# A two-layer graph network with relation messages on one core: sorted groups gathered with node blocks stationary, and dense layers multiplied in one orientation

### What is the reference?

```python
def mean(x):                                   # _weighted_neighbor_mean
    agg = segment_sum(x[dst] * w[:, None], src, N)
    return agg / maximum(segment_sum(w, src, N), 1e-12)[:, None]
def sage(x, W, b):                             # dense layer
    return relu(concatenate([x, mean(x)], axis=1) @ W.T + b)
h = sage(sage(x, W1, b1), W2, b2)
x = layernorm(x + h / maximum(norm(h, axis=1), 1e-12))
coef = w_comp[etype]                           # E x 8
msg = sum_b (x[src] @ weight[b]) * coef[:, b][:, None] * edge_weight1
x = layernorm(x + relu(segment_sum(msg, dst, N) + bias_param))
```

### Which lines change?

It changes two things. In the last part 256 instead of 192 tiles are sorted by source, padded to 280 and taken four in a group; the number of groups stays 70, and the steps fall from 86 to 82, the indirect fetches from 1376 to 1312, while the scattered records grow from 192 to 256 transfers. In a group the node blocks of X are now the stationary operand and the 0/1 matrix of all four tiles (512 columns) the moving one: 7 products in place of 21. Their result is transposed, so ScalarE copies it, TensorE turns it back in four transposes (a new `turn` unit), and ScalarE copies that. In the dense layers only the transposed product is made, two products of up to 512 columns for a chunk, the bias comes in with ScalarE's Relu, and the form with nodes on partitions is made by one transpose for each block, three row blocks later (`turned`). In layer 2 the squares and the residual read PSUM. Buffers move to make room, and groups are spread differently over the steps.

```diff
@@ constants
-REGION = 192
+REGION = 256
 CLASSES = 7
 CLASS_BLOCKS = NBLK // CLASSES
-CLASS_TILES = 30
-PER = 3
+CLASS_TILES = 40
+PER = 4
 GROUPS = CLASSES * CLASS_TILES // PER
 GROUP_CLASS = CLASS_TILES // PER
 SLOTS = CLASSES * CLASS_TILES * P
 PAD_RUN = SLOTS // P
 WIDE = 44
 WIDE_BASIS = BASES * WIDE
-HEAD2_MAX = 2 * 512 - WIDE
-GROUP_AT = {1 + q + q // 10: q for q in range(GROUPS)}
+HEAD2_MAX = 3 * 512 - WIDE
+GROUP_AT = {1 + q + q // 24: q for q in range(GROUPS)}
...
-OUT_ORDER = list(range(2, 11)) + [0, 1, 11, 12]
-OUT_AT = [(OUT_TILES * (c + 1) + LATEST - REGION) // RING - 1 for c in range(2, 11)] + [79, 81, STEPS - 2, STEPS - 1]
+OUT_ORDER = list(range(3, 11)) + [0, 1, 2, 11, 12]
+OUT_AT = [(OUT_TILES * (c + 1) + LATEST - REGION) // RING - 1 for c in range(3, 11)] + [74, 75, 77, STEPS - 2, STEPS - 1]
 
 UNITS = []
 for step in range(STEPS):
     parts = [("tile", q) for q in range(4)]
     if step in GROUP_AT:
-        parts[3:3] = [("wide", 0), ("wide", 1)]
-        parts.append(("wide", 2))
+        parts = [("tile", 0), ("tile", 1), ("turn", 0), ("tile", 2), ("wide", 0), ("wide", 1), ("tile", 3), ("wide", 2), ("wide", 3)]
...
@@ buffers
+        ST2 = [t.rearrange("p (k e) -> p k e", e=PER * P) for t in (h1_flat[:, 0:CLASS_BLOCKS * PER * P], cut(13824, CLASS_BLOCKS * PER * P))]
+        GT = [cut(18672 + j * PER * P, PER * P) for j in range(2)]
+        G2 = [cut(19840 + j * PER * D, PER * D).rearrange("p (t c) -> p t c", c=D) for j in range(2)]
+        HR2 = [h1_flat[:, 3584 + j * 512:4096 + j * 512] for j in range(2)]
+        HY2 = [h1_flat[:, 4608 + j * 512:5120 + j * 512] for j in range(2)]
...
+        def turned_bank(c):
+            return 3 if c >= len(PASS_CHUNKS[0]) and c % 2 else 7
...
@@ ScalarE: layer 1
+                act.wait_ge(s_hT, c + 1)
+                nc.scalar.activation(XT[:, cols(at, nb)], bank(7, n), ACT.Relu, bias=bcol[:, 0:1]).then_inc(s_h1T, 1)
                 act.wait_ge(s_node, c + 1)
                 if c == PASS_CHUNKS[1][0]:
                     act.wait_ge(s_pos, 1)
-                nc.scalar.activation(H1[:, at:at + nb, :].rearrange("p a b -> p (a b)"), bank(b, n), ACT.Relu).then_inc(s_h1, 1)
-                act.wait_ge(s_hT, c + 1)
-                nc.scalar.activation(XT[:, cols(at, nb)], bank(7, n), ACT.Relu, bias=bcol[:, 0:1]).then_inc(s_h1T, 1)
+                nc.scalar.activation(H1[:, at:at + nb, :].rearrange("p a b -> p (a b)"), bank(b, n), ACT.Copy).then_inc(s_h1, 1)
...
@@ ScalarE: layer 2
+            def hidden(c):
+                n, h = CHUNKS[c][1] * P, c % 2
+                act.wait_ge(s_hT, len(CHUNKS) + c + 1)
+                if c >= 2:
+                    act.wait_ge(s_node, len(CHUNKS) + c - 1)
+                nc.scalar.activation(HR[h][:, 0:n], bank(turned_bank(c), n), ACT.Relu, bias=bcol[:, 2:3]).then_inc(s_relu, 1)
+            def squares(c):
+                at, nb, b = CHUNKS[c]
+                h = c % 2
                 act.wait_ge(s_node, len(CHUNKS) + c + 1)
-                if c >= 2:
-                    act.wait_ge(s_y, c - 1)
-                nc.scalar.activation(HR[h][:, 0:n], bank(b, n), ACT.Relu).then_inc(s_relu, 1)
-                act.wait_ge(s_relu, c + 1)
-                act.sem_inc(s_go_act, 1)
                 for j in range(nb):
-                    nc.scalar.activation(SQ[:, j * P:(j + 1) * P], HR[h][:, j * P:(j + 1) * P], ACT.Square,
-                                         accum_out=st[:, h, 0, j:j + 1]).then_inc(s_sq, 1)
+                    nc.scalar.activation(SQ[:, j * P:(j + 1) * P], bank(b, P, j * P), ACT.Square, accum_out=st[:, h, 0, j:j + 1]).then_inc(s_sq, 1)
                 act.wait_ge(s_sq, at + nb)
                 nc.scalar.activation(st[:, h, 1, 0:nb], st[:, h, 0, 0:nb], ACT.Sqrt).then_inc(s_nrm, 1)
+            def deviation(c):
+                nb, h = CHUNKS[c][1], c % 2
                 act.wait_ge(s_var, c + 1)
                 nc.scalar.activation(st[:, h, 3, 0:nb], mv[:, h, 0:nb, 1], ACT.Sqrt, bias=eps_ln[:, 0:1]).then_inc(s_std, 1)
-                if c == PASS_CHUNKS[0][-1]:
+            for p in range(4):
+                hidden(PASS_CHUNKS[p][0])
+                for c in PASS_CHUNKS[p]:
+                    if c + 1 in PASS_CHUNKS[p]:
+                        hidden(c + 1)
+                    squares(c)
+                    if c - 1 in PASS_CHUNKS[p]:
+                        deviation(c - 1)
+                deviation(PASS_CHUNKS[p][-1])
...
@@ ScalarE: groups
+                    elif kind == "turn":
+                        nc.scalar.activation(G2[q % 2].rearrange("p t c -> p (t c)"), bank(n % 2), ACT.Copy).then_inc(s_uc, 1)
...
-                        nc.scalar.activation(G2[q % 2].rearrange("p t c -> p (t c)"), bank(2, PER * D), ACT.Copy).then_inc(s_gc, 1)
+                        nc.scalar.activation(GT[q % 2], bank(2), ACT.Copy).then_inc(s_gc, 1)
...
@@ TensorE: layers
             def linear(l, c):
                 at, nb, b = CHUNKS[c]
+                n = nb * P
                 pe.wait_ge(s_ng, l * len(CHUNKS) + c + 1)
+                to = 7
                 if l:
+                    to = turned_bank(c)
                     pe.wait_ge(s_h1T, len(CHUNKS))
+                    if c == len(PASS_CHUNKS[0]):
+                        pe.wait_ge(s_sortcp, 4)
+                    if c > len(PASS_CHUNKS[0]) + 1:
+                        pe.wait_ge(s_relu, c - 1)
+                    elif to == 7 and c:
+                        pe.wait_ge(s_relu, c)
+                nc.tensor.matmul(bank(to, n), WT_sb[:, 2 * l, :], XT[:, cols(at, nb)], start=True, stop=False)
+                nc.tensor.matmul(bank(to, n), WT_sb[:, 2 * l + 1, :], NT[c % 2][:, 0:n], start=False, stop=True).then_inc(s_hT, 1)
+            def turned(l, c):
+                at, nb, b = CHUNKS[c]
+                if l:
+                    pe.wait_ge(s_relu, c + 1)
+                else:
+                    pe.wait_ge(s_h1T, c + 1)
                 for j in range(nb):
-                    nc.tensor.matmul(bank(b, P, j * P), XT[:, cols(at + j, 1)], WT_sb[:, 2 * l, :], start=True, stop=False)
-                    nc.tensor.matmul(bank(b, P, j * P), NT[c % 2][:, j * P:(j + 1) * P], WT_sb[:, 2 * l + 1, :], start=False, stop=False)
-                    last = nc.tensor.matmul(bank(b, P, j * P), ones[0:1, :], bias[:, l, :], start=False, stop=True)
+                    last = nc.tensor.transpose(bank(b, P, j * P), HR[c % 2][:, j * P:(j + 1) * P] if l else XT[:, cols(at + j, 1)], ident[:])
                 last.then_inc(s_node, 1)
-                if l == 0:
-                    nc.tensor.matmul(bank(7, nb * P), WT_sb[:, 0, :], XT[:, cols(at, nb)], start=True, stop=False)
-                    nc.tensor.matmul(bank(7, nb * P), WT_sb[:, 1, :], NT[c % 2][:, 0:nb * P], start=False, stop=True).then_inc(s_hT, 1)
...
+                        if l == 1 and p == 2 and k == 0:
+                            pe.wait_ge(s_sortcp, 4)
...
+                            if k % 4 == 3 and 1 <= k // 4 <= len(todo):
+                                turned(before[0], todo[k // 4 - 1])
+            final = list(PASS_CHUNKS[3])
+            linear(1, final[0])
+            for c in final:
+                if c + 1 in final:
+                    linear(1, c + 1)
+                turned(1, c)
...
@@ TensorE: groups
-                for c in range(PER):
-                    for j in range(CLASS_BLOCKS):
-                        last = nc.tensor.matmul(bank(2, D, c * D), ST2[q % 2][:, c, j, :], X[:, q // GROUP_CLASS * CLASS_BLOCKS + j, :],
-                                                start=(j == 0), stop=(j == CLASS_BLOCKS - 1))
+                for j in range(CLASS_BLOCKS):
+                    last = nc.tensor.matmul(bank(2), X[:, q // GROUP_CLASS * CLASS_BLOCKS + j, :], ST2[q % 2][:, j, :],
+                                            start=(j == 0), stop=(j == CLASS_BLOCKS - 1))
                 last.then_inc(s_gs, 1)
...
+                elif kind == "turn":
+                    q = GROUP_AT[s]
+                    pe.wait_ge(s_gc, q + 1)
+                    for c in range(PER):
+                        last = nc.tensor.transpose(bank(n % 2, P, c * P), GT[q % 2][:, c * P:(c + 1) * P], ident[:])
+                    last.then_inc(s_u, 1)
                 else:
                     q = GROUP_AT[s]
-                    pe.wait_ge(s_gc, q + 1)
+                    pe.wait_ge(s_uc, UNIT[s, "turn", 0] + 1)
...
@@ VectorE: layers
-                    dve.wait_ge(s_node, m - 1)
-                    dve.wait_ge(s_hT, min(m - 1, len(CHUNKS)))
+                    dve.wait_ge(s_hT, m - 1)
...
-                    link(nc.vector.scalar_tensor_tensor(HY[h][:, j * P:(j + 1) * P], HR[h][:, j * P:(j + 1) * P], st[:, h, 2, j:j + 1], X[:, at + j, :], ALU.mult, ALU.add))
+                    link(nc.vector.scalar_tensor_tensor(HY[h][:, j * P:(j + 1) * P], bank(b, P, j * P), st[:, h, 2, j:j + 1], X[:, at + j, :], ALU.mult, ALU.add))
...
@@ VectorE: groups
```

(50 more changed lines are left out.)

61 lines of the change are left out of this document (23 added, 38 removed).

### Where does the old version spend its time?

How to read it: one execution, slowest core, us unless ns; L and a number is a source line. 1 busy time by engine, 2 the same in 40 slices (tenths; PEclk the granted TensorE clock), 3 DMA queues, 4 the chain that set the end, 5 groups by cost and what they waited for, 6 DMA issues and landing times.

```text
span 4310.6 us, 52055 instructions
## 1 busy us (share of the span) xinstructions
PE 3550.7 (82%) x18700; PEld 2662.5 (62%) x18700; DVE 2325.8 (54%) x3955; ACT 1323.8 (31%) x3496; POOL 1664.0 (39%) x1647
## 2 busy tenths in 40 slices
PE   3888888888999999999948777787787877777844
PEld 3777777775544445544436666676666766666743
DVE  8999999995676650210134434344444444444423
ACT  6999999991000000000001111111111111111111
POOL 3000000000038770000036665666666666666664
PEclk7999999999999999999968878888787888888866
DMA  6666666668788897889821111111111111111111
GB/s 182 175 180 179 181 182 180 180 179 279 233 267 250 246 295 261 264 275 294 270 85 45 46 44 43 45 46 45 46 44 47 46 45 48 44 46 45 45 50 37
DMA packets 448663, 591.98 MB, mean 137 GB/s; under 512 B 39207, under 2 KB 372941, under 8 KB 448403
## 3 DMA queue, kind: packets, MB, share of 16 engines
q1 hardware_dynamic: 395651, 490.50, 37.6%
q0 software_dynamic: 52752, 98.09, 8.8%
HBM read 420.66 MB, written 167.79 MB: 137 GB/s over the span
## 4 chain that ended last, share of the span: by engine, by line
PE 54%; DVE 14%; ACT 11%; issue 10%; another core or an unknown queue 8%; DMA 2%; DVEq 1%; POOL 0%; SPq 0%; ACTq 0%; POOLq 0%
PE PS L836 23%; PE PS L893 11%; ACT arena L559 6%; PE PS L908 5%; PE PS L924 5%; DVE arena L1067 4%; ACT arena L575 4%; DVE arena L1065 4%; PE PS L915 3%; PE PS L876 1%; DVE arena L1071 1%; DMA arena<-adjacency 1%; DVE XT L1300 1%; PE PS L885 1%
## 5 line engine op out<-in xcount | busy, mean ns | idle before, releaser
L514 POOL DMA_INDIRECT arena<-x_table,rec x1376 | 1318.3, 958 | 1338.8 <-DMA x_table<-X 589.1
L741 PE MATMUL PS<-arena 128*98 128x128 f32 x6272 | 802.4, 280 | 114.1 <-ACT arena L575 77.8
L741 PEld LDWEIGHTS PS<-arena 128*98 128x98 f32 x6272 | 707.2, 166 | 204.2 <-ACT arena L575 102.2
L893 PE MATMUL PS<-X,H 128*128 128x128 f32 x2940 | 559.4, 347 | 293.1 <-issue 289.5
L893 PEld LDWEIGHTS PS<-X,H 128*128 128x128 f32 x2940 | 502.4, 255 | 339.7 <-issue 339.2
L559 ACT ACTIVATE arena<-arena 128x98 f32<-128x98 f32 x1960 | 567.6, 378 | 15.9 <-DVE arena L1065 13.7
L836 PE MATMUL PS<-arena,X 128*128 128x512 f32 (+1 forms) x1274 | 526.1, 571 | 13.4 <-DMA arena<-adjacency 13.1
L1259 DVE TENSOR_TENSOR arena<-PS,arena 128x512 f32<-128x512 f32 x172 | 110.8, 686 | 764.9 <-remote 739.7
L836 PE MATMUL PS<-arena,H 128*128 128x512 f32 (+1 forms) x1274 | 519.7, 569 | 0.2 <-issue 0.2
L908 PE MATMUL PS<-arena 128*128 128x64 f32 x2752 | 383.1, 291 | 152.2 <-ACT arena L666 106.6
L908 PEld LDWEIGHTS PS<-arena 128*128 128x128 f32 x2752 | 375.9, 209 | 212.7 <-ACT arena L666 109.6
(11 more groups left out here) (211 smaller groups left out, 2368.1 us busy)
## 6 DMA issues: line engine op xcount, KB each, us to landing
arena<-adjacency SPq DMA_DIRECT2D x294, 768.0 KB
adjacency<-arena SPq DMA_DIRECT2D x196, 784.0 KB
arena<-adjacency SPq DMA_DIRECT2D x98, 832.0 KB
arena<-x_table,rec POOLq DMA_INDIRECT x1376
sorted_records<-arena POOLq DMA_INDIRECT x192
out<-arena SPq DMA_DIRECT2D x12, 256.0 KB
x_table<-X SPq DMA_DIRECT2D x10, 256.0 KB, 4.2
edge_records<-H SPq DMA_DIRECT2D x1, 2304.0 KB
```

What stands on the lines that cost most here:

```text
L514: pool.indirect_dma_start(G[:, t % 32, :], None, x1_d, bass.IndirectOffsetOnAxis(ap=SRC[:, t:t + 1], axis=0)).then_inc(s_gath[n % 8], 16)
L741: last = nc.tensor.matmul(bank(2 * q + j // 4, P, j % 4 * P)[0:M1, :], S1[:, r, :], S2[:, r, :], start=True, stop=True)
L893: last = nc.tensor.matmul(bank(2, D, c * D), ST2[q % 2][:, c, j, :], X[:, q // GROUP_CLASS * CLASS_BLOCKS + j, :], start=(j == 0), stop=(j ...
```

### How fast was the old version?

| what | value |
|---|---|
| median of 3 executions | 4314.27 us (4310.14 to 4324.91) |
| the profiled execution: time, span | 4312.36 us, 4310.6 us |
| mean granted TensorE clock | 0.892 of full speed |
| PE busy | 3550.7 us (82%) |
| DVE busy | 2325.8 us (54%) |
| ACT busy | 1323.8 us (31%) |
| POOL busy | 1664.0 us (39%) |

### What happened to the run time?

Change in run time: +1.4%.

The changed kernel takes 4371.57 us (median of 8 executions, 4367.11 to 4388.63) against 4315.26 us for the kernel before (8 executions, 4309.88 to 4327.67). The ratio is 1.0136, with an interval of 1.0117 to 1.0155: slower by 56 us, where 4070 us had been forecast. The profiled execution took 4402.08 us (span 4400.3 us), some 30 us above the median, so readings of its trace overstate the loss by about that much. Busy are PE 3674.5 us (84%), DVE 2422.1 us (55%), ACT 1403.6 us (32%) and POOL 1657.6 us (38%); the mean granted clock is 0.906. TensorE is busy 124 us longer than before, in records of which there are fewer.

A forecast was written before the change was run, and what follows sets the result against it. TensorE was taken to bound the dense layers, TensorE and GpSimd's fetches closely the edge steps (23.2 us a group step). Savings of 70 + 84 + 88 = 242 us gave 4070 us, 8 chances in 10 between 3985 and 4140 us.

The forecast's parts named there:

- The dense layers: Dense layers, TensorE the bound: it sheds some 88 us, but adjacency loads would need about 288 GB/s, so 70 us counted.
- The larger scatter has room before it is needed: Dense layers: the scatter grown to 256 transfers was taken to fit beside the adjacency loads, with no time charged.
- The group's products, 12.3 us falling to 7.9: Edge steps: a group's products, 12.3 us busy plus idle, become fourteen 512-column records at 0.57 us each, 7.9 us.
- The put-backs, 2.3 us: Edge group steps: transposes, a fourth wide product and wider base products add back about 2.3 us of TensorE work.
- the floor of the fetches, 22.1 us: Edge steps: GpSimd's fetches, 1.38 us each without waits for TensorE, would still take 22.1 us a step.
- The last term of the sum: Edge steps: four ordinary steps fewer, at 22.1 us each, save 88 us.
- The rival: Edge steps: the turn chain stalls TensorE some 6 us a group, clock falls, 28 us steps, near 4400 us; slower: 0.03.

### Why was the prediction wrong?

The forecast was 4070 us from three gains: 70 us in the dense layers, 84 us because a group step would fall from 24.4 to about 23.2 us, and 88 us for four ordinary steps fewer. The kernel became 56 us slower.

The main cause is the fourth sorted tile in each group, that is the enlargement from 192 to 256 sorted tiles. The changed kernel with 192 tiles, three in a group, the old spread of groups over the steps, and everything else new took 4245.84 us, 1.9% less than before; with 256 tiles it takes 4371.57 us, 1.4% more. So the enlargement costs 3.2% of the time, 126 us by the medians and 140 us by the ratios to the kernel before, and with the old orientation it costs 3.4% (4268.6 and 4418.22 us). Laid end to end: the dense layers alone give -1.3%, the new orientation with three tiles another -0.6%, the fourth tile +3.2%, together +1.4%.

The enlargement costs on both sides of the first fetch. In the profiled executions the kernel with four tiles in a group took 154 us longer than the one with three: 74 us of it lie in front of the first fetch, in the dense layers, and 79 us between the first fetch and the last. There each step became 2.5 us longer (23.95 to 26.46 us), some 176 us over 70 of them, and four steps fewer give back only some 90. The 2.5 us are about what the added columns cost: 14 records of the group's products with 128 more each, 16 of the base products with 44 more, two of 352 for a fourth wide product and two with 128 more for the row of sources are 3456 columns, 2.9 us at the 0.435 us for 512 columns measured below (an estimate).

**The dense layers: right, and nearly so in size.** With their change alone the kernel took 4268.6 us, 58 us less than before, for 70 forecast. In the changed kernel, with 256 tiles, the gain was lost again in the same stretch.

**"The larger scatter has room before it is needed": this step failed.** It was judged by when its result is needed, which isn't until the edge steps. What counts is what it does to the adjacency loads that run beside it. With 64 scattered transfers sent again in a kernel that keeps 192 tiles, the time rose from 4245.84 to 4293.38 us, about 47 us. In that kernel and in the changed one TensorE is busy only 82 of the 120 us from 1600 to 1720, with 172 and 171 GB/s coming in; without those transfers it is busy for all 120 at 293 GB/s. That alone eats most of the gain of the dense layers. The other 24 of the 74 us in front of the first fetch are not explained by the number of transfers: with 256 tiles TensorE is behind before 1600 us already (328.36 busy us of 360, where it was 344.51 with the 64 sent again), and why wasn't tried. Where the transfers collide with the loads (in the queues, in the descriptors or in memory) wasn't tried.

**The group's products, 12.3 us falling to 7.9: this step failed, and it carried the sum.** The price of the old 42 records was read as their busy time plus the idle time in front, while the new 14 were priced without any idle time. With the products made twice the kernel took 318 us longer, which is 4.5 us for 42 records of 128 columns, 0.108 us each. The other 7.8 us did not double with them. The new 14 records of 512 columns take 6.09 us in the changed kernel without its fetches, 0.435 us each. By these prices the change of that term is +1.6 us, not -4.4, and per tile nothing is saved at all: 1.5 us both ways, since seven blocks times 128 columns have to pass through for each tile, whichever operand is stationary. The Trainium skill, "TensorE: Matmul & The Clock Gate", section "Wait — 56ns, not 53.3ns?", has the start-to-start time of back-to-back matmuls go with the number of columns of the moving operand. By that rule, the runs agree: four times the columns cost 4.0 times as much. Its figure for 512 columns at 2.4 GHz, 215.7 ns, is half of what a float32 record took here at a granted clock of 0.98.

**The put-backs, 2.3 us, and the floor of the fetches, 22.1 us: the first isn't shown to be wrong, the second didn't bind.** The forecast put back 2.3 us in a group step for the transposes, a fourth wide product and wider base products, and took GpSimd's 22.1 us a step as the nearest bound. The mean step rose from 24.28 to 26.46 us (24.31 us with the dense change alone). Of these 2.2 us the products explain 1.6, so all else together added 0.6 us: the put-backs, less whatever the new orientation gave back. The two weren't taken apart. GpSimd's own pace stayed at 1.39 us a fetch without its waits for TensorE, but these waits rose from 133 to 246 us in 1500. In the profiled executions the 70 steps with a group sum to 1869 us where it was 1719, and the ordinary ones to 246 us for 11 where it was 335 for 15, so the edge steps lose some 60 us. The last term of the sum, 88 us for four ordinary steps fewer, agrees with these 89 us.

**What the 7.8 us are.** In the trace of before they are mostly some six gaps among a group's 42 records, 6.2 us of the 11.8 us from the first start to the last, mostly of 0.7 and 1.4 us; and 15 of the records follow each other at 0.21 us with the granted clock at half, where 17 follow at 0.11 us at the full one. In the changed kernel such pauses come with the fetches. With all but the first 32 fetches left out the changed kernel took 3849.6 us instead of 4371.57, the step fell from 26.46 to 20.02 us, and the granted clock in the edge steps was 0.98 instead of 0.87. In a step of the trace the same records take 12.38 us in an unbroken row without the fetches, and 18.46 us with them; the gaps between them are put down to "issue". Between the 14 records of a group there are 109 long gaps in all 70 groups with the fetches and 3 without. Some 2.2 us of the 6.4 between the two steps would be GpSimd's own pace (16 fetches at 1.39 us are 22.2 us, an estimate from the rows); the step is 4.3 us longer than that, so neither engine alone sets it. That the pauses go with the fetches is shown, in this kernel and not in the one before; how the fetches make them isn't. Within a group's products the kernel has no wait, so there TensorE isn't waiting for rows to land; how much of the rest of the step is such a wait, in a ring of only two steps, and how much is the lower clock wasn't told apart. It stays open too why the new orientation, which saves no columns, is 0.6% faster with three tiles and 0.8% with four; with three tiles its products hold three gaps a group where the old ones held six, which would fit, but wasn't isolated.

**The rival.** It named a time, 4400 us, near the one measured, but not for its reason. It had the turn (product, copy, transpose and copy) stall TensorE by 6 us a group. With four tiles and no turn the kernel took 4418.22 us, and with the turn and three tiles 4245.84 us. Nor did the granted clock fall in the edge steps: it was 0.87 where it had been 0.82.

### What carries over to other kernels?

Busy time plus the idle time in front of a group of records isn't their price: here it read 12.3 us for records that cost 4.5. Price a change of TensorE work by columns moved, or double the work once and divide the difference. A swap of stationary and moving operand that leaves the moved columns per tile as they are saved under 1% here. Work moved from fetches to TensorE, where the fetches already wait for TensorE, cost more than the fetches saved: some 176 us in the steps for 90. And ask of every small transfer not only when it is needed but which bulk loads run beside it.

### What did the runs show of the hardware?

- A kernel with 1312 indirect fetches of 128 rows took 522 us less of its 4371.57 without all but 32 of them, though the fetches had waited 245.9 us in 1500 for TensorE. With them, the same unbroken 12.38 us of records became 18.46 us, and the granted clock fell from 0.98 to 0.87. The DMA engines were at a share of only 0.16 in that stretch, so what they moved didn't fill them.
- 64 scattered transfers of 128 small records each, beside adjacency loads, cost about 47 us, 0.7 us each; in the 120 us in which they ran, what the DMA engines moved fell from 293 to 172 GB/s, and their share went down as well, from 0.89 to 0.62.
- A float32 record of 128 moving columns was worth 0.108 us in the measured time and one of 512 columns 0.435 us in the trace, where the profile's mean duration says 349 and 610 to 783 ns: the durations overlap and can't be added up.
- Records of one group with no wait between them start 0.11 us apart (128 columns) or 0.43 us (512) where the granted clock is full, 0.21 or 0.85 us where it is at half, and in between beside the fetches come gaps of mostly 0.7 and 1.4 us. How the fetches bring them about is open.
